# Cross attention: where the sync queue sends the row of maxima

### What is the reference?

```python
x = x + _L0_xattn_ref(_layernorm(x), ctx_2048, ...)   # banded, with projections
x = x + _L1_xattn_ref(_layernorm(x), ctx_2048, ctx_2048)   # unbanded

def _L0_xattn_ref(mask, encodings, w_in, b_in, w_out, b_out, w_ct, b_ct, local_size):
    ...
    qkv = x @ w_in.T + b_in
    q, k, v = jnp.split(qkv, 3, axis=-1)
    ...
    scores = jnp.einsum('bqhd,bkhd->bhqk', q, k) / jnp.sqrt(jnp.asarray(d, q.dtype))
    band = jnp.abs(idx[:, None] - idx[None, :]) <= local_size
    scores = jnp.where(band[None, None], scores, neg)
    attn = jax.nn.softmax(scores, axis=-1)
    o = jnp.einsum('bhqk,bkhd->bqhd', attn, v).reshape(n, t, e)
    ...
```

### Which lines change?

In the banded stage the row of half 0 of the next pair is sent right after the store, before the placing of half 0 of the pair after next. The unbanded stage keeps the order of before.

```diff
                     place_maxima(p, u, 1)
                     if there(p + 2):
                         store(p + 2, u)
+                    if banded and not last:
+                        place_maxima(p + 1, 1 - u, 0)
+                    if there(p + 2):
                         place(p + 2, u, 0)
-                    if not last:
+                    if not banded and not last:
                         place_maxima(p + 1, 1 - u, 0)
                     if there(p + 2):
                         place(p + 2, u, 1)
```

### What does the profiler show before the change?

One profiled execution on the slowest core, in us unless ns is written; L12 is line 12 of the kernel. 1 busy time (PEld: TensorE's weight loads), 2 busy tenths in 40 slices (PEclk: granted clock), 3 DMA queues, 4 the chain that ended last, 5 costly groups with the idle time before them and its releaser, 6 DMA issues. The chain is left out here.

```text
span 2873.3 us, 55107 instructions
## 1 busy us (share of the span) xinstructions
PE 2247.8 (78%) x19084; PEld 1596.6 (56%) x19084; DVE 1850.9 (64%) x5654; ACT 1165.6 (41%) x2616; POOL 896.5 (31%) x1488
## 2 busy tenths in 40 slices
PE   4777658888888885599986999478888888549886
PEld 3666535555555553599975777334444444425553
DVE  4999956766666666655543666467777777415345
ACT  1222224444444443222224666246565655313222
POOL 3555622222222121466660000212222222143522
PEclk9888769999999897799997999779999999669998
DMA  3000042333223330000003000343333433022434
GB/s 106 1 1 0 1 114 74 85 79 81 74 74 85 78 82 4 1 2 2 2 16 130 2 2 1 109 93 101 92 102 93 102 92 86 7 83 76 145 119 155
DMA packets 252306, 183.17 MB, mean 64 GB/s; under 512 B 29056, under 2 KB 246304, under 8 KB 251264
## 3 DMA queue, kind: packets, MB, share of 16 engines
q1 hardware_dynamic: 240416, 156.52, 20.6%
q0 software_dynamic: 7456, 18.92, 1.8%
q10 hardware_dynamic: 4160, 4.19, 0.5%
HBM read 94.47 MB, written 83.51 MB: 62 GB/s over the span
## 5 line engine op out<-in xcount | busy, mean ns | idle before, releaser
L747 ACT ACTIVATE xattn_pr<-ps 128x384 f32<-128x384 f32 (+1 forms) x1024 | 536.6, 543 | 467.5 <-PE ps L491 281.8
L488 PE MATMUL ps<-xattn_qp,xattn_kp 128*128 128x192 bf16 (+1 forms) x2048 | 428.8, 270 | 93.6 <-DMA xattn_qp<-xattn_mrow 92.7
L475 PE MATMUL ps<-xattn_kp,xattn_qp 96*128 96x192 bf16 (+1 forms) x2048 | 386.7, 272 | 78.3 <-DVE xattn_mx L621 32.9
L621 DVE TENSOR_REDUCE xattn_mx<-ps 128x2 f32<-128x512 f32 x512 | 335.7, 677 | 154.1 <-PE ps L475 148.2
L506 PE MATMUL ps<-xattn_pr,xattn_vs 128*32 128x256 f32 (+1 forms) x4096 | 318.6, 384 | 19.9 <-ACT xattn_o L752 19.8
L617 DVE CUSTOM_DVE_ANT_0 xattn_masked<-ps,xattn_band 128x192 bf16<-128x192 f32 x1024 | 325.2, 354 | 8.4 <-issue 5.8
L488 PEld LDWEIGHTS ps<-xattn_qp,xattn_kp 128*128 128x128 bf16 x2048 | 189.5, 100 | 242.8 <-DMA xattn_qp<-xattn_mrow 120.2
L475 PEld LDWEIGHTS ps<-xattn_kp,xattn_qp 96*128 96x128 bf16 x2048 | 189.2, 102 | 133.6 <-DVE xattn_mx L621 54.7
L491 PE MATMUL ps<-xattn_band,xattn_ident 128*128 128x192 bf16 x1024 | 225.6, 259 | 0.0
L978 PE MATMUL ps<-ffn_parts,gate_up_t 128*128 128x128 bf16 x3072 | 194.4, 221 | 2.1 <-DVE ffn_parts L1096 2.1
L978 PEld LDWEIGHTS ps<-ffn_parts,gate_up_t 128*128 128x128 bf16 x3072 | 184.2, 98 | 16.3 <-DVE ffn_parts L1096 2.5
(11 more groups left out here) (304 smaller groups left out, 4736.7 us busy)
## 6 DMA issues: line engine op xcount, KB each, us to landing
xattn_rows<-xattn_parts SPq DMA_DIRECT2D x128, 192.0 KB, 2.1
xattn_qp<-xattn_rows SPq DMA_DIRECT2D x256, 96.0 KB, 2.9
xattn_kp<-xattn_rows SPq DMA_DIRECT2D x256, 96.0 KB, 3.2
xattn_rows<-xattn_parts SPq DMA_DIRECT2D x128, 128.0 KB, 2.1
moe_rows_in<-region_zero SPq DMA_DIRECT2D x6, 1677.0 KB, 7.3
moe_xb<-moe_rows_in SPq DMA_DIRECT2D x78, 129.0 KB, 2.1
xattn_rows<-xattn_parts SPq DMA_DIRECT2D x128, 64.0 KB, 1.8
moe_row<-moe_rows_out SPq DMA_DIRECT2D x16, 512.0 KB, 8.3
```

Source lines behind the costliest of these rows:

```text
L475: mm = nc.tensor.matmul(ps[:, BANK_S + j % RING, mt * D:mt * D + width], qp[u][s][0:R_MAX, h, mt * P:(mt + 1) * P], kp[u][s][0:R_MAX, h, l ...
L488: mm = nc.tensor.matmul(out, kp[u][s][:, h, nt * P:(nt + 1) * P], qp[u][s][:, h, lo:lo + width], start=True, stop=not banded)
L621: ins = nc.vector.tensor_reduce(mx[s][:, h * NT:(h + 1) * NT], ps[:, BANK_S + j % RING, :].rearrange("p (m n) -> p m n", m=NT), AX.X, ALU.max)
L747: nc.scalar.activation(out, src, ACT.Exp, scale=HD ** -0.5).then_inc(exped, 1)
```

### How fast was the old version?

| | |
|---|---|
| time, median of 3 runs | 2892.37 us (2889.06 to 2894.8) |
| the profiled execution: time, span | 2875.17 us, 2873.3 us |
| mean granted TensorE clock | 0.903 |
| busy over the span: PE, DVE, ACT, POOL | 78%, 64%, 41%, 31% |
| banded stage, PE busy in 480 to 640, 640 to 800, 800 to 960 us | 133.4, 134.5, 134.4 us |
| the same, DVE busy | 107.9, 106.8, 107.4 us |
| the same, granted clock | 0.96, 0.94, 0.95 |
| issues of `place_maxima` (L437), both stages | 128, median 0.73 us each |
| transfers of `place`, issue to landing | 2.2 / 3.0 / 4.4 us (min, median, max) |

### Faster or slower?

Change in run time: -2.8%.

The changed kernel takes 2812.86 us (median of 4 runs, 2809.21 to 2816.54) against 2893.59 us (4 runs, 2889.06 to 2899.81): a ratio of 0.972, 95% interval 0.9697 to 0.9742.

What follows compares the result with a forecast made beforehand. The prediction took TensorE to bound the banded stage; 31 waits of 2.1 us (65 us) less 15 us returned in other waits gave 2892 - 50 = 2842 us, 8 times in 10 between 2824 and 2864 us.

Steps and rivals of the forecast that it cites:

- The wait that goes, 2.1 us a pair: Banded stage: the row sent some 2.3 us sooner ends nearly all of TensorE's wait for it, 31 x 2.1 = 65 us.
- The placing, later by 0.25 us, costs nothing: Sync queue: placing of half 0 starts at 711.5, not 711.24; its rows are wanted only next pair, so nothing is lost.
- 0.5 us a pair given back in other waits: Banded stage: TensorE's waits for VectorE (24.5 us) and split maxima (27.7 us) grow, taking back 0.5 us a pair, 15 us.
- TensorE sets the pace of the stage: Banded stage: TensorE is the pacing engine, busy 134.5 of 160 us between 640 and 800 us, against VectorE's 107.
- The sum, 31 x 2.1 - 15 = 50 us: Whole kernel: 65 us of waits removed less 15 us given back leaves 50 us, 2892 - 50 = 2842 us.
- The strongest way to no gain: Banded stage: waits for VectorE and GpSimd replace the 2.1 us, row issue adds 8 us: about 2900 us; slower had chance 0.02.

### Why the gain was larger than forecast

The main cause of the measured 80.7 us is that TensorE no longer waits in each banded pair for the row of maxima of half 0, which before was sent behind the wait for a landed store and four placing transfers. The wait was 54.3 us in 26 pairs, 2.09 us each, and is gone. With the gaps went the falls of TensorE's clock (16 in 26 pairs before, 1 after), which made its work 27.3 us shorter and which the forecast had left out. Sent from ScalarE's queue, with the placing left in its old order, the row gives the same time (2813.5 us); with the changed order kept and only a late second copy waited for, the kernel takes 2916.6 us. So the wait is the cause, and not the order of the transfers.

**The wait that goes, 2.1 us a pair.** Right. The forecast had the row sent 2.3 us sooner and in time for TensorE; in one pair of the changed kernel near 765 us it left 0.02 us after it was ready and TensorE did not stop.

**The placing, later by 0.25 us, costs nothing.** Nearly right. TensorE now waits 9.9 us in 15 places of 26 pairs for placed keys, 0.38 us a pair. But with the row sent from ScalarE's queue, and so none ahead of the placing, the wait is 9.8 us. It is not the later placing, then; most likely it is the shorter pair, in which the keys must be there sooner.

**0.5 us a pair given back in other waits.** The size was right, the parts were not: 16.2 us in 26 pairs is 0.62 us each, of which the waits for VectorE and the split maxima are 0.24 us and the placed keys 0.38 us.

**TensorE sets the pace of the stage.** Not before the change. With three useless matmuls in the gap of each pair the clock was at 0.99 and TensorE's own work some 24 us shorter in 26 pairs, yet the kernel gained only 6.6 us. A chain that goes through the late row held the pair, as told below. This did not harm the forecast of the wait, since the change opens that chain.

**The sum, 31 x 2.1 - 15 = 50 us.** This is the step that failed: it holds no term for TensorE's own work. The forecast took the 134.5 us in 160 of TensorE's busy time as fixed. The same 4734 matmuls took 490.3 us before and 463.1 us after, 1.05 us a pair less, since the granted clock went from 0.94 to 1.00. The sign of it stood in the table of the kernel before: a clock under 1.00 in a stage with one idle gap of 2 us a pair. With it the sum of a pair is 2.09 - 0.62 + 1.05 = 2.52 us, against 65.0 / 26 = 2.50 us measured, and 32 pairs give 80 us. That this is the measured 80.7 us is in part luck, as the traces have 69.0 us for the whole stage: its other 6 pairs gained 4.0 us together. The profiled execution of before was 18 us under the median of its runs. 10 us of this may lie behind the stage, in code that the change doesn't touch: it took 1751.8 us there, and 1754.6 to 1772.1 us in the six other traces; why it varies stays open.

That the idle gap lowers the clock is shown: with five or three useless matmuls in it and the row as late as before, the clock of the stage rose from 0.94 to 0.99. The Trainium skill, "TensorE: Matmul & The Clock Gate", Part 1, says the same of the mechanism: the half rate is the default and activity lifts it. It also says, in its section on oscillation, to reckon the loss as the throttled time times the missing share of the clock. By that rule the kernel before would lose 0.06 x 583.8 = 35 us in the stretch of those 26 pairs (583.8 us long, mean granted clock 0.94), an estimate; the trace has 27.3 us more busy time, and the run with three extra matmuls, which gave back nearly all of the clock, gained only 6.6 us (12 runs). The measurement decides: as long as the row was late the clock was worth about 6.6 us.

The reason is a ring, a chain of work that comes back to its own start one round later. A pair of the kernel before lasted as long as the way from the projections over rounding (ScalarE and GpSimd), stores and their landing, placing and row back to TensorE (10.29 + 3.49 + 3.00 us) and from there, 5.67 us, to the next projections. The low clock began at the end of the gap, and so at the start of that last step, which became only 0.22 us shorter with the clock up. Most of the rest went into waits: over a stretch of 26 pairs with three extra matmuls in each gap TensorE's own work was 26 us shorter (about 2 us of it work that fell outside the stretch), 18.2 us went into waits for VectorE and GpSimd and 8.1 us into a longer wait for the row. With the row early 27.3 us of work go and 16.2 us come back in waits, so 27.3 - 16.2 = 11 us come on top of the 54.3 us. How much of the 16.2 us is due to the clock, and how much to the closed gap, no run separates: none has the row early and the clock low. A pair then is TensorE's work, 463.07 / 26 = 17.81 us, plus 2.14 us of remaining idle time.

**The strongest way to no gain,** that VectorE and GpSimd would hold TensorE by the same 2.1 us, did not happen: their waits grew by 6.3 us in 26 pairs.

**The granted clock, cause or effect.** In one pair of before two placing issues took 2.24 us in place of 0.81; the row left later, TensorE idled for 3.01 us, and then the clock was at 0.50 for 7 us. The pair took 24.17 us where undisturbed ones took 21.7. The low clock followed from the late row. From the use of the row to the next projections it took 6.52 us in place of 5.42, so 1.1 of the 2.4 us lost lie in the stretch of the low clock, and the rest ahead of it. On the mean of the pairs this last step was only 0.22 to 0.24 us longer than with the gap filled.

### What carries over to other kernels?

- A queue that waits in program order holds back everything behind the wait. Put first what is ready first and is needed soonest; here a 12 KB row stood behind a wait for 768 KB of stores, and two lines of order were worth 2.8%.
- Before a wait is priced, follow it once around to itself. If the ring closes over other engines, a faster TensorE gives little until it is opened; once it is open the new period is the engine's work at its full clock plus the waits that stay, and not the old period less the wait.
- If TensorE idles in each round and its granted clock is under 1.00, add the clock to the sum as a term of its own. Here it was 1.05 us of work a pair once the wait was gone; with the wait left in place the kernel gained only 6.6 us in all from a better clock.

### What did the runs show of the hardware?

The row of 12 KB took 3.00 us from issue to use behind four transfers of 96 KB, and 2.35 us behind two (means; in the second case TensorE stopped for it in about every second pair). With nothing placed ahead of it this can't be read, as TensorE no longer waited for it. Issued on ScalarE's queue the row cost the same 0.73 us of issue as on the sync queue, and no delay is to be seen: the pair was 19.96 us against 19.95. The Trainium skill, "Trainium Kernel Development and Optimization", Key Constraints, says that issuing from several engines only saves the sequencer's issue time, as all queues run on the same 16 DMA engines; the equal times of 2813.5 and 2812.9 us agree with it.

An issue on the sync queue is not always as quick as its median: the two placing issues that took 0.81 us in the pair near 711 us took 2.24 us in the one near 574 us. What held them there stays open.
